# Two Up products of each batch placed later, beside the others, and the gates turned by one transpose

## What was changed

The first two Up products of every batch move from places -42.665 and -40.737 to -38.9 and -38.85, just ahead of the third. On ScalarE no Exp stage is left between the first five, so that the nine pass in groups of five and four. The four gate transposes ([128, 16] each, into 16 partitions x 512) become one ([128, 64], into 64 partitions x 128), the copy has the new shape, and the store to DRAM puts the rows back in the order [expert, token].

```diff
-    up=[-42.665, -40.737, -38.785, -38.501, -38.442, -36.876, -36.66, -35.489, -34.449],
+    up=[-38.9, -38.85, -38.785, -38.501, -38.442, -36.876, -36.66, -35.489, -34.449],
...
-        m.gT = m.yT[0:NR0, :]
+        m.gT = m.yT[0:NT * NR0, 0:P]
     def gT(b, i):
         pe.wait_ge(s["gate"], b + 1)
         ps = bank(("gT", b, i))
-        for t in range(NT):
-            ins = pe.transpose(ps[0:NR0, t * P:(t + 1) * P], m.gate[:, t, :], ident)
-        ins.then_inc(s["gT_mm"], 1)
+        pe.transpose(ps[0:NT * NR0, 0:P], m.gate.rearrange("p t r -> p (t r)"), ident).then_inc(s["gT_mm"], 1)
...
-        act.copy(m.gT, wk(("gT", b, i))[0:NR0, :]).then_inc(s["gT"], 1)
+        act.copy(m.gT, wk(("gT", b, i))[0:NT * NR0, 0:P]).then_inc(s["gT"], 1)
...
-        sp.dma_start(m.gate_d, m.gT).then_inc(s["d_gate"], 16)
+        sp.dma_start(m.gate_d.rearrange("r (t l) -> t r l", t=NT), m.gT).then_inc(s["d_gate"], 16)
```

## The program it belongs to

```python
up_s = jnp.einsum('th,seh->tse', xt, shared_up)
shared = jnp.einsum('tse,she->th', jax.nn.gelu(up_s, approximate=False), shared_down)
probs = jax.nn.softmax(xt @ router_w.T, axis=-1)
topk_p, topk_i = jax.lax.top_k(probs, TOP_K)
gate = jnp.zeros_like(probs).at[jnp.arange(xt.shape[0])[:, None], topk_i].add(topk_p)
up_r = jnp.einsum('th,reh->tre', xt, routed_up)
act = jax.nn.gelu(up_r, approximate=False) * gate[:, :, None]
routed = jnp.einsum('tre,rhe->th', act, routed_down)
return (shared + routed).reshape(b, s, h)
```

## The kernel as it stood

| what | value |
|---|---|
| time, median of 3 runs | 1231.99 us (1230.94 to 1232.93) |
| time of the profiled execution | 1232.06 us |
| its span | 1230.7 us |
| TensorE (PE) busy | 1154.9 us, 94% |
| ScalarE (ACT) busy | 906.8 us, 74% |
| VectorE (DVE) busy | 902.7 us, 73% |
| GpSimd (POOL) busy | 637.2 us, 52% |
| TensorE's share of the chain that ended last | 74% |
| table loads on ScalarE, Up's and the scores' lines | 45 and 42, 1283 ns each |
| TensorE work of the gate transposes (L670) | 10.1 us, 64 matmuls; one record is 272 ns |
| first Gelu of two batches in a row | 519.93 and 577.97 us, 58.04 us apart |
| VectorE idle just before its step at 519.21 us | 0.17 us, ended by TensorE |

### Profiler output for the unedited kernel

One profiled execution on the slowest core, in us unless ns is written; L12 is line 12 of the kernel. 1 busy time (PEld: TensorE's weight loads), 2 busy tenths in 40 slices (PEclk: granted clock), 3 DMA queues, 4 the chain that ended last, 5 costly groups with the idle time before them and its releaser, 6 DMA issues.

```text
span 1230.7 us, 28493 instructions
## 1 busy us (share of the span) xinstructions
PE 1154.9 (94%) x9792; PEld 685.6 (56%) x9792; DVE 902.7 (73%) x2439; ACT 906.8 (74%) x1224; POOL 637.2 (52%) x857
## 2 busy tenths in 40 slices
PE   6778999999999999999999999999997889899998
PEld 3344454545454545455554545454543466799997
DVE  4548888888888888888888888888879573345554
ACT  3133887878787888788888878787884868567775
POOL 2342646474646565555646464746463202048886
PEclk9778999999999999999999999999997899999999
DMA  4760607152433526160606061424464400025543
GB/s 142 176 132 14 129 16 165 41 106 68 79 99 48 116 38 121 27 135 12 137 10 137 21 127 43 104 70 76 104 180 83 124 23 10 19 43 63 62 58 31
DMA packets 93802, 98.11 MB, mean 80 GB/s; under 512 B 12624, under 2 KB 73552, under 8 KB 93264
## 3 DMA queue, kind: packets, MB, share of 16 engines
q1 hardware_dynamic: 80960, 86.72, 32.3%
q0 software_dynamic: 12272, 8.92, 5.6%
q10 hardware_dynamic: 432, 0.66, 0.1%
HBM read 68.98 MB, written 26.23 MB: 77 GB/s over the span
## 4 chain that ended last, share of the span: by engine, by line
PE 74%; ACT 12%; DVE 7%; issue 5%; POOL 2%; DMA 0%; ACTq 0%; DVEq 0%; POOLq 0%
PE PS L803 11%; PE PS L688 11%; PE PS L843 10%; PE PS L638 7%; PE PS L770 6%; PE PS L788 5%; PE PS L854 5%; ACT flow L957 4%; ACT L957 3%; PE PS L630 3%; PE PS L652 2%; DVE nm L1226 2%; PE PS L755 2%; PE PS L619 2%; ACT early L881 2%
## 5 line engine op out<-in xcount | busy, mean ns | idle before, releaser
L1398 POOL TENSOR_SCALAR_AFFINE_SELECT flow<-flow 128x256 f32<-128x256 f32 (+1 forms) x448 | 192.1, 442 | 343.2 <-ACT flow L957 340.6
L957 ACT ACTIVATE flow<-PS 128x1024 f32<-128x1024 f32 x320 | 319.6, 1027 | 42.8 <-PE PS L788 41.6
L1226 DVE TENSOR_REDUCE nm<-PS 128x2 f32<-128x1024 f32 x128 | 154.8, 1221 | 64.4 <-PE PS L755 64.3
L948 ACT COPY qp<-PS 4x1024 f16<-4x1024 f16 x128 | 128.2, 1002 | 64.7 <-PE PS L778 63.6
L803 PE MATMUL PS<-flow 128*32 128x512 f32 (+3 forms) x2048 | 169.0, 449 | 2.0 <-POOL flow L1398 0.5
L688 PE MATMUL PS<-early,down 128*128 128x512 f32 x288 | 148.9, 629 | 9.1 <-POOL early L1383 9.1
L1383 POOL TENSOR_TENSOR early<-early 128x512 f32<-128x512 f32 x120 | 152.5, 1293 | 8.4 <-DMA early<-gate_rows 8.1
L638 PE MATMUL PS<-xnT,up 128*128 128x512 f32 x288 | 147.0, 613 | 0.0
L1422 POOL DMA_INDIRECT out_y<-X,rowu x71 | 110.5, 1556 | 60.5 <-DMA out_y<-X 34.0
L843 PE MATMUL PS<-xsT,w1s 128*128 128x128 f32 x1136 | 139.2, 276 | 1.2 <-DVE act L1325 1.1
L1322 DVE SCALAR_TENSOR_TENSOR tanh<-tanh,PS 128x512 f32<-128x512 f32 x71 | 48.8, 687 | 121.0 <-ACT tanh L991 105.0
(11 more groups left out here) (164 smaller groups left out, 1998.8 us busy)
## 6 DMA issues: line engine op xcount, KB each, us to landing
early<-gate_rows SPq DMA_DIRECT2D x128, 256.0 KB, 4.7
qp<-relay_q SPq DMA_DIRECT2D x64, 128.0 KB
kp<-relay_k SPq DMA_DIRECT2D x64, 128.0 KB
xsb<-xs SPq DMA_DIRECT2D x71, 65.0 KB, 1.9
relay_k<-qkh SPq DMA_DIRECT2D x32, 128.0 KB, 6.5
out_y<-X SPq DMA_DIRECT2D x16, 256.0 KB, 6.8
early<-in_w SPq DMA_DIRECT2D x1, 4096.0 KB, 12.6
relay_q<-qkh SPq DMA_DIRECT2D x16, 128.0 KB, 2.3
```

Source lines behind the costliest of these rows:

```text
L948: ins = act.copy(m.qp[b % 2][at:at + MR, 2 * g:2 * g + 2, :], rows)
L957: act.activation(m.pt[:, n % RING, :], m.PS[:, i:i + 2, :].rearrange("p k c -> p (k c)"), ACT.Exp, scale=1.0 / SCALE).then_inc(s["exp"], 1)
L1226: dve.tensor_reduce(nm[:, 3, 2 * n:2 * n + 2], ps, AX_X, ALU.max, negate=True).then_inc(s["max"], 1)
L1398: ins = pool.affine_select(part, part, [[0, part.shape[1]], [1, P]], ALU.is_ge, nothing, base=0, channel_multiplier=-1)
```

## Measured

The kernel now needs 0.83% more time.

The changed kernel takes 1241.34 us (median of 4 runs, 1240.64 to 1242.38) against 1231.47 us before on the same chip: a ratio of 1.0083, 95% interval 1.0071 to 1.0096. It is slower by 9.9 us. The profiled execution took 1242.38 us, its span is 1241.1 us.

What follows compares the result with a forecast made beforehand. TensorE was taken to bound the kernel where the change acts. New idle of 0.9 us per batch, less 0.33 and 0.1, gave +0.45, or +7 us over 16 batches: 1238.5 us predicted, range 1227 to 1248.

Steps and rivals of the forecast that it cites:

- a new wait of about 0.9 us per batch: New TensorE idle time per batch: 0.65 us ahead of attn0 and another 0.25 us at the gate.
- +0.45 us per batch: Net loss per batch: 0.9 us of new idle time, less 0.33 and 0.1 us; +7 us over 16 batches.
- VectorE, which waited only 0.66 us ahead of those maxima: VectorE before the kv masks: gains only about 0.83 us where TensorE comes 0.97 us earlier, so attn0 waits 0.65 us.
- three fewer remove about 0.33 us per batch, 5 us over 16: Gate transposes on TensorE: four take 0.60 us, one alone 0.27 us, so one in place of four saves that much.
- nearly nothing: Two table loads per batch (1.28 us each) off ScalarE: worth at most 0.1 us per batch, as TensorE hardly waits for it.
- TensorE alone bounds the kernel: Where the change acts, TensorE is busy 57.26 of 58.04 us; only its work removed or new idle time moves the end.
- The burst of five products later: The five Up products now grouped later in the batch: finds ScalarE ahead and should cost nothing.

## Afterwards

### Why the prediction was right in its forecast, and which steps failed

**The main cause.** Moving the two Up products took away the work that TensorE did while VectorE and ScalarE answered it. The one that a run isolated is VectorE's: it masks the kv product in four operations, 0.77 us, and only then can TensorE start attn0, the product of q with the masked matrix. TensorE then idles longer in every batch: 0.41 us ahead of attn0, 0.31 us ahead of the gate transpose, 0.27 us ahead of the transposes of the maxima (mrows). Two waits further on grow by 0.32 us together, two other stretches shrink by 0.40 us, and the single transpose gives 0.35 us back, so that a batch takes 58.61 us in place of 58.07. That is 7.0 us over the 13 batches from 2 to 15; 3.6 us are lost by the end of batch 2. With the products moved alone the kernel took 1244.5 us, with the gate transpose alone 1231.7, as before. With the masks between the kv product and attn0 cut from 0.77 to about 0.23 us the changed kernel fell from 1241.3 to 1236.7 us and its batch from 58.61 to 58.24 us, while the same cut in the kernel before did nothing (1231.7 us). That shows the round trip for 0.37 of the 0.54 us per batch; the rest is read from the trace and was not isolated.

**Right: slower, by a new wait of about 0.9 us per batch.** The forecast was 0.65 us at attn0 and 0.25 us at the gate transpose; 0.41 and 0.31 us were measured, and 0.27 us in a third place. 1238.5 us was forecast (its own terms, +7 us on 1231.99, give 1239.0), 1241.3 measured. That +0.45 us per batch came so near the measured 0.54 is in part luck: the wait at attn0 was put too high by 0.24 us and the wait at mrows, 0.27 us, was not seen at all.

**Failed: "VectorE, which waited only 0.66 us ahead of those maxima", holds attn0 up.** VectorE's two maxima were taken for what delays the masks. They end at 530.02 us and VectorE idles 0.35 us before the masks begin at 530.38, released by the kv product. The path is TensorE's kv product, VectorE's masks, TensorE's attn0; what was missing is work between the first and the last. In the kernel before the masks begin at 524.09 us, also right behind the kv product (522.05 + 2.00 = 524.05 us), and the second Up product and the scores keep TensorE busy to 525.38 us, beyond the masks' end at 524.87.

**Missing: the bank of the q product.** PSUM banks are given out by age in the order of the stages. With the first product gone from its place, the transposes of the maxima got the bank of the q product, and wait for ScalarE's Relu of it, which ends at 527.97 us (527.28 + 0.69) ahead of their start at 528.11. In the kernel before they started at 521.82 us, while that Relu still ran (to 521.95). The changed kernel, and the one with only the products moved, each have 11 such waits between 200 and 840 us, 2.3 us of visible idle time; the kernel before has none. Its share of the time, 0.27 us per batch, is read from starts in the trace and was not isolated by a run. Timeline of ScalarE, the Relu before and after:

```profile
521.26 0.69 ACT L889 ACTIVATE qT<-PS,cols 128x512 f32<-128x512 f32 x1 [0.74 <-PE PS L645]
...
527.28 0.69 ACT L887 ACTIVATE qT<-PS,cols 128x512 f32<-128x512 f32 x1 [1.77 <-PE PS L645]
```

**Failed: "three fewer remove about 0.33 us per batch, 5 us over 16".** On TensorE the size is right: 0.30 us start to start (0.53 to 0.23) where nothing else holds the next stage. But alone it was worth nothing, 1231.7 against 1231.65 us, because TensorE then waited 0.31 us for an Exp that stands behind a Gelu and a table load on ScalarE; the next stage starts 0.15 us behind the end of that Exp in both kernels. Beside the moved products it was worth 0.30 us per batch (periods of 58.91 and 58.61 us), 3.2 us in the medians (1244.5 to 1241.3), of the 5 us that were forecast.

**Half right: the table loads are worth "nearly nothing".** No gain came from the 29 loads that went, 37 us of ScalarE. In one place the order of Gelu and Exp did matter: with a Gelu and a load ahead of the Exp the single transpose gained nothing, without them 0.30 us per batch. Whether the load or the Gelu in front of it matters more was not separated. The Trainium skill, "ScalarE: Activation LUTs", section "What ACT_TABLE_LOAD costs", gives 1283 ns for the load and about 1380 ns more for a drain, 2.66 us per switch. This trace agrees on the 1283 ns and shows no drain around it. In the timeline of ScalarE of the changed kernel the Gelu ahead of a load ends at 541.79 + 0.60 = 542.39 us and the Exp behind it starts at 543.70, 1.31 us for the switch:

```profile
541.79 0.60 ACT L879 ACTIVATE early<-PS 128x512 f32<-128x512 f32 x1 [0.53 <-PE PS L638]
542.40 1.28 ACT L955 ACT_TABLE_LOAD   x1
543.70 1.02 ACT L955 ACTIVATE flow<-PS 128x1024 f32<-128x1024 f32 x1
```

**Failed: TensorE alone bounds the kernel, read from 57.26 busy us of 58.** With the single transpose alone, a saving of 0.30 us of its work per batch, the kernel took 1231.7 us as before, so ScalarE's chain had a hold on the period too. The Trainium skill, "Perfetto Trace Analysis", section "Identifying the Most-Contended Engine", warns that the busy share of matmuls is not a good measure of how close a kernel is to its limit, because pipelined instructions look smaller in the trace. Here the share misled in another way: it was 99% in the stretch, and less work gained nothing.

**Mostly right: "The burst of five products later ... should cost nothing".** Behind the burst two waits grew by 0.32 us together (0.15 and 0.17) and one stretch shrank by 0.22 us; ahead of it one shrank by 0.18 us. The first of the two is TensorE waiting for the Exp at 543.70 us of the rows above: its next scores start 1.39 us after the values in place of 1.24. These four were not separated by a run, so the burst may cost up to 0.32 us.

**Missing: the early batches.** At the end of batch 2 the change is 3.6 us behind. With the first three batches' products put back the kernel took 1237.7 us, 3.6 us less, of which 1.6 us are what three ordinary batches lose. The other 2 us do not come with the moved products alone: in that kernel batch 2 ends 1.5 us behind, with the single transpose alone 1.5 us ahead. TensorE's granted clock may take part. From 20 to 40, 100 to 120 and 120 to 140 us it was 0.83, 0.83 and 1.00 before, and 1.00, 0.74 and 0.91 after; from 58 to 116 us TensorE had been busy 39.11 of 58 us after against 44.57 before. Only the last stretch sorts the kernels by the early loss: from 120 to 140 us the clock is 1.00 with the products moved alone, with the transpose alone and with the first three batches put back, and 0.91 in the changed kernel with and without the later masks, whose batch 2 ends 3.6 and 3.9 us behind. A clock 0.09 lower over 20 us is worth at most 1.8 us, an estimate from these rows. How much is the clock and how much are waits stays open.

### What to carry to other kernels

A product that stands alone between two stages which answer each other through another engine may be what hides that answer: before moving it, subtract it from the time between the request and the use, and compare what is left with the answer's length (here 0.5 us of scores against 0.77 us of masks). Where buffers are handed out by the order of the stages, list for each moved neighbour which stage now frees its buffer; here such a wait took 0.27 us per batch, read from the trace and not isolated by a run, and 1.8 us when attn0 and the gate transpose were moved too. A saving on an engine that looks 99% busy is worth something only if no other engine's chain ends within that saving behind it.

### What the runs showed that was not expected

Stages on two engines can hold the period at the same time: in the kernel before, 0.30 us less on TensorE gave 0.31 us of visible waiting, and the three mask operations less on VectorE gave nothing. Moving attn0 and the gate transpose by less than one unit of place cost 42 us (1283.7 against 1241.3 us). A batch took 61.5 in place of 58.61 us, and 1.8 us of these 2.9 are the gate transpose's wait for a bank that VectorE still has to empty. And the granted clock of the early stretches differed between the kernels: from 20 to 40 us it was 1.00 in the kernels with the products moved in all batches, and 0.83 to 0.91 in those with the first batches' products at their old places. From 100 to 120 us it was 0.83 in the kernel before and 0.74 in the others, also with the single transpose alone, where batch 2 ended 1.5 us ahead: the lower clock there does not go with a loss of time.
